# Splitting the keys with the queries in a four-layer transformer: three-part keys built on all 128 partitions, and sums moved within the attention layer

## The edit

The residual, middle and low parts of the keys are now computed on all 128 partitions together with those of the queries, and not on the 96 key rows alone. The keys are then put together from all three parts by three operations: a product of the high part with a 0/1 column plus a second column that holds the ones of the extra rows, plus the middle part times a column, plus the low part times a column. Before, one operation on 96 rows gave them out of residual and middle part. GpSimd no longer fills the rows of ones. The keys of chunk 0 are made behind the first residual of chunk 1. The last chunk's residual stands ahead of all steps (it was in step -6), its low part in step -5 and its keys in step -4 (both were in step 2). The division by the sums stands 7 steps into the next group of heads instead of 10. The two Hadamard sums stand at steps 4 and 7 of the last group instead of 6 and 8, and the folds begin at step 2 instead of 6.

```diff
--- before.py
+++ after.py
@@ -105,7 +105,8 @@
     c["hadamard"] = h.astype(f)
     c["group64"] = (i[:, None] // 64 == i[None, :] // 64).astype(f)
     p = np.where(i < SROWS, i % PARTS, -1)
-    c["krow"] = np.stack([-f(1) * (p >= 3), -f(1) * (p == 5), (i >= SROWS) & (i % 2 == 1)], 1).astype(f)
+    c["krow"] = np.stack([(p >= 0) & (p < 3), (i >= SROWS) & (i < SROWS + MROWS), (p == 3) | (p == 4), p == 5,
+                          (i >= SROWS) & (i % 2 == 1)], 1).astype(f)
     inv = (1.0 / 10000.0 ** (np.arange(0, 64, 2, dtype=f) / f(64))).astype(f)
     ang = np.arange(T, dtype=f)[:, None] * inv[None, :]
     cos, sin = np.cos(ang).astype(f), np.sin(ang).astype(f)
@@ -812,14 +813,14 @@
             l1_residual(k, dve, 0, 1)
             normed(len(EARLY) - 1)
     l1_low(k, dve, 0)
-    l1_keys(k, dve, 0)
     l1_residual(k, dve, 1, 0)
+    l1_keys(k, dve, st, 0)
     l1_residual(k, dve, 1, 1)
     l1_low(k, dve, 1)
-    l1_keys(k, dve, 1)
+    l1_keys(k, dve, st, 1)
     l1_residual(k, dve, 2, 0)
     l1_low(k, dve, 2)
-    l1_keys(k, dve, 2)
+    l1_keys(k, dve, st, 2)
 
 
 
@@ -839,7 +840,7 @@
 ROWS_OF_HIGH, ROWS_OF_MID, ROWS_OF_LOW = (0, 3, 5), (1, 4), (2,)
 
 
-PAIRS1, INVERSE1, ROWS1, SPREAD1, NORMED1 = 8, 2, 3, 4, 10
+PAIRS1, INVERSE1, ROWS1, SPREAD1, NORMED1 = 8, 2, 3, 4, 7
 
 
 class Plan1:
@@ -918,8 +919,8 @@
 HIGHS1 = [(1, 2), (4, 5), (7, 7), (9, 9)]
 VALUES1 = [3, 6, 8, 10]
 RES1 = [2, 4, 5, 6]
-HADAMARD_AT1 = {P1.first[NI1 - 1] + 6: 0, P1.first[NI1 - 1] + 8: 1}
-FOLD_FROM1 = P1.first[NI1 - 1] + 6
+HADAMARD_AT1 = {P1.first[NI1 - 1] + 4: 0, P1.first[NI1 - 1] + 7: 1}
+FOLD_FROM1 = P1.first[NI1 - 1] + 2
 BIAS1_AT = {P1.first[8 + c] + 5: c for c in range(NC)}
 
 
@@ -960,7 +961,8 @@
     a.mk = take([P, P])
     a.mqb = take([P, P], BF16)
     a.mkb = take([P, P], BF16)
-    a.krow = take([P, 3])
+    a.krow = take([P, 5])
+    a.kpart = take([P, 2, CH], BF16)
     a.NM = take([P, 2, TPC, G1])
     a.MA = take([P, 2, 2, TPC, G1])
     a.Mr = take([P, TPC, G1])
@@ -1130,7 +1132,7 @@
         if c >= 2:
             act.wait_ge(a.prj, VALUES1[c - 2])
         act.activation(a.VT[SROWS:P, c % 2, :], PS[SROWS:P, first + banks - 1, :], ACT.Identity,
-                       bias=a.krow[SROWS:P, 2:3]).then_inc(a.vt, 1)
+                       bias=a.krow[SROWS:P, 4:5]).then_inc(a.vt, 1)
     act.activation(a.hb[c][:, part, :], PS[:, first:first + banks, :], ACT.Copy).then_inc(a.ev, 1)
 
 
@@ -1144,8 +1146,7 @@
 def l1_middle(k, act, c):
     a = k.l1
     act.wait_ge(a.res, RES1[c])
-    act.activation(a.mb[c][:, 0:2, :], a.r1[:, 0:2, :], ACT.Copy)
-    act.activation(a.mb[c][0:SROWS, 2, :], a.r1[0:SROWS, 2, :], ACT.Copy).then_inc(a.mid, 1)
+    act.activation(a.mb[c], a.r1, ACT.Copy).then_inc(a.mid, 1)
 
 
 def l1_residual(k, dve, c, half):
@@ -1154,36 +1155,34 @@
     dve.wait_ge(a.ev, HIGHS1[c][half])
     if c >= 1 and half == 0:
         dve.wait_ge(a.mid, c)
-        dve.wait_ge(a.low, 2 * c)
+        dve.wait_ge(a.low, 2 * c - 1)
     first = 6 if c < 2 else 4 * (c - 2)
-    kbank = first if c < 2 else first + 2
-    if half == 0:
-        last = dve.tensor_tensor(a.r1[:, 0:2, :], PS[:, first:first + 2, :], a.hb[c][:, 0:2, :], ALU.subtract)
-    if half == 1 or c >= 2:
-        last = dve.scalar_tensor_tensor(a.r1[0:SROWS, 2, :], a.hb[c][0:SROWS, 2, :], a.krow[0:SROWS, 0:1],
-                                        PS[0:SROWS, kbank, :], ALU.mult, ALU.add)
-    last.then_inc(a.res, 1)
+    part, banks = (slice(0, 2), 2) if c < 2 and half == 0 else (slice(2, 3), 1) if c < 2 else (slice(0, 3), 3)
+    dve.tensor_tensor(a.r1[:, part, :], PS[:, first:first + banks, :], a.hb[c][:, part, :], ALU.subtract).then_inc(a.res, 1)
 
 
 def l1_low(k, dve, c):
     a = k.l1
     dve.wait_ge(a.mid, c + 1)
     dve.wait_ge(a.res, RES1[c])
-    dve.tensor_tensor(a.lb[c][:, 0:2, :], a.r1[:, 0:2, :], a.mb[c][:, 0:2, :], ALU.subtract).then_inc(a.low, 1)
-
-
-def l1_keys(k, dve, c):
+    dve.tensor_tensor(a.lb[c], a.r1, a.mb[c], ALU.subtract).then_inc(a.low, 1)
+
+
+def l1_keys(k, dve, st, c):
     a = k.l1
-    dve.scalar_tensor_tensor(a.KS[0:SROWS, CH * c:CH * (c + 1)], a.mb[c][0:SROWS, 2, :], a.krow[0:SROWS, 1:2],
-                             a.r1[0:SROWS, 2, :], ALU.mult, ALU.add).then_inc(a.low, 1)
+    if c >= 1:
+        dve.wait_ge(a.low, 2 * c)
+    st.link(dve.tensor_scalar(a.kpart[:, 0, :], a.hb[c][:, 2, :], a.krow[:, 0:1], a.krow[:, 1:2], ALU.mult, ALU.add))
+    st.link(dve.scalar_tensor_tensor(a.kpart[:, 1, :], a.mb[c][:, 2, :], a.krow[:, 2:3], a.kpart[:, 0, :],
+                                     ALU.mult, ALU.add))
+    dve.wait_ge(a.low, 2 * c + 1)
+    dve.scalar_tensor_tensor(a.KS[:, CH * c:CH * (c + 1)], a.lb[c][:, 2, :], a.krow[:, 3:4], a.kpart[:, 1, :],
+                             ALU.mult, ALU.add).then_inc(a.low, 1)
 
 
 def l1_set(k, pool, st):
     a = k.l1
     pool.memset(a.VT[0:SROWS, :, :], 0.0).then_inc(a.z, 1)
-    pool.wait_ge(k.l0.rs_p, NC)
-    pool.memset(a.KS[SROWS:P, :], 1.0).then_inc(a.z, 1)
-    pool.wait_ge(a.z, 2)
     pool.wait_ge(a.ld, L1_LOADS)
     pool.tensor_copy(a.mqb, a.mq).then_inc(a.z, 1)
     pool.tensor_copy(a.mkb, a.mk).then_inc(a.z, 1)
@@ -1198,7 +1197,7 @@
     flat = PS[:, :, :].rearrange("p b n -> p (b n)")
     pe.wait_ge(a.res, RES1[2])
     pe.wait_ge(a.ev, VALUES1[2])
-    pe.wait_ge(a.z, 4)
+    pe.wait_ge(a.z, 3)
 
     def unit(u):
         i, t, h0, nh, kc0, nkc, n = P1.units[u]
@@ -1433,14 +1432,14 @@
             dve.wait_ge(a.mrow, 16 * (i - 1))
         dve.tensor_copy(a.MT[0:MROWS * G1, i % 2, :], PSb[0:MROWS * G1, 2 * (x % 2), 0:CH]).then_inc(a.m1, 1)
 
+    l1_residual(k, dve, LAST1, 0)
     for n in P1.steps:
         if n in P1.mt_at:
             maxima_rows(P1.mt_at[n])
-        if n == FIRST1 + 1:
-            l1_residual(k, dve, LAST1, 0)
-        if n == FIRST1 + 9:
+        if n == FIRST1 + 2:
             l1_low(k, dve, LAST1)
-            l1_keys(k, dve, LAST1)
+        if n == FIRST1 + 3:
+            l1_keys(k, dve, st, LAST1)
         for u in P1.units_at[n]:
             unit(u)
             if u in P1.last_unit and P1.units[u][0] >= 8:
```

## The program it belongs to

```python
q = (x @ Wq).reshape(Bsz, Tlen, H, D)
k = x @ Wk
v = x @ Wv
scores = jnp.einsum('bihd,bjd->bhij', q, k) / jnp.sqrt(jnp.float32(D))
...
scores = jnp.where(causal, scores, -jnp.inf)
attn = jax.nn.softmax(scores, axis=-1)
out = jnp.einsum('bhij,bjd->bihd', attn, v).reshape(Bsz, Tlen, C)
return out @ Wo + bo
...
x = _layernorm(x + _L1_attn_ref(x, L1_attn_Wq, L1_attn_Wk, L1_attn_Wv, L1_attn_Wo, L1_attn_bo), axis=-1)
x = _layernorm(x + _L1_ffn_ref(x, L1_ffn_SU_ug, L1_ffn_SU_dp, L1_ffn_Wscale_ug, L1_ffn_Wscale_dp, L1_ffn_W_up, L1_ffn_W_gate, L1_ffn_W_down), axis=-1)
```

## Baseline

| | |
|---|---|
| time, median of 3 runs | 1589.32 us (1588.53 to 1589.51) |
| the profiled execution's own time | 1589.51 us |
| its span in the profile | 1587.7 us |
| TensorE busy | 1509.0 us (95%) |
| VectorE busy | 1033.7 us (65%) |
| ScalarE busy | 780.5 us (49%) |
| GpSimd busy | 362.7 us (23%) |
| chain that ended last, by engine | PE 80%, DVE 12%, ACT 3%, issue 3%, POOL 1% |
| the maxima (L1403, VectorE) | 326.8 us busy in 320 instructions, 4% of the chain |

### One profiled run, no edit

The page is one execution under the profiler, slowest core; times in us unless marked ns, Lnnn a source line. Parts: engine busy times, 40 slices in busy tenths (PEclk is TensorE's granted clock), DMA queues, the critical chain, the costliest instruction groups (busy, mean ns, idle before and its releaser), DMA issues.

```text
span 1587.7 us, 35631 instructions
## 1 busy us (share of the span) xinstructions
PE 1509.0 (95%) x14908; PEld 944.1 (59%) x14908; DVE 1033.7 (65%) x1866; ACT 780.5 (49%) x1801; POOL 362.7 (23%) x404
## 2 busy tenths in 40 slices
PE   7999889999999999899999989999999999999998
PEld 4667455444444444445666647777777777764556
DVE  4678678888898875624436965367787778842223
ACT  2431447777768887231111254377767677641110
POOL 2322000001000004100000044344555555630000
PEclk9999889999999999999999999999999999999999
DMA  6000231000000003100000040000000020000000
GB/s 195 2 2 8 80 87 21 13 10 10 14 3 14 3 13 116 61 2 19 1 0 0 1 133 1 7 1 8 1 8 1 1 91 1 2 0 1 14 14 27
DMA packets 31822, 39.05 MB, mean 25 GB/s; under 512 B 7531, under 2 KB 26606, under 8 KB 31150
## 3 DMA queue, kind: packets, MB, share of 16 engines
q1 hardware_dynamic: 31662, 36.77, 8.0%
HBM read 23.79 MB, written 2.10 MB: 16 GB/s over the span
## 4 chain that ended last, share of the span: by engine, by line
PE 80%; DVE 12%; ACT 3%; issue 3%; POOL 1%; DMA 0%; SPq 0%; POOLq 0%; ACTq 0%; DVEq 0%
PE PS L1264 7%; PE PS L1494 7%; PE PS L1500 7%; PE PS L1219 7%; PE PS L1523 7%; PE PS L2743 6%; PE PS L1250 6%; DVE arena L1403 4%; PE PS L2250 4%; PE PS L2730 3%; PE PS L2708 3%; PE PS L2573 2%; PE PS L340 2%; PE PS L2220 2%; PE PS L2589 2%
## 5 line engine op out<-in xcount | busy, mean ns | idle before, releaser
L1333 ACT ACTIVATE arena<-PS 128x512 f32<-128x512 f32 (+3 forms) x640 | 313.7, 534 | 119.7 <-PE PS L1254 57.5
L1403 DVE TENSOR_REDUCE arena<-PS 128x1 f32<-128x1024 f32 (+7 forms) x320 | 326.8, 1059 | 56.5 <-PE PS L1222 40.6
L1250 PE MATMUL PS<-arena 99*32 99x512 bf16 (+3 forms) x2560 | 210.8, 350 | 1.4 <-ACT arena L1333 1.0
L1219 PE MATMUL PS<-arena 96*32 96x512 bf16 (+3 forms) x2560 | 184.2, 356 | 18.1 <-DVE arena L1403 17.1
L1264 PE MATMUL PS<-arena 128*32 128x512 f32 (+3 forms) x1280 | 148.2, 536 | 2.2 <-ACT arena L1339 1.4
L191 POOL TENSOR_TENSOR rstd<-ve,mhalf 128x4 f32<-128x4 f32 x31 | 31.7, 1022 | 503.7 <-DVE ve L219 503.6
L2894 ACT ACTIVATE arena<-arena 128x128 f32<-128x128 f32 x256 | 122.7, 485 | 0.0
L1494 PE MATMUL PS<-XT,arena 128*128 128x512 f32 x256 | 120.4, 592 | 0.9 <-DVE arena L1731 0.9
L2743 PE MATMUL PS<-arena 128*128 128x256 f32 x512 | 121.0, 379 | 0.2
L1500 PE MATMUL PS<-XT,arena 128*128 128x512 f32 x256 | 120.3, 592 | 0.0
L1219 PEld LDWEIGHTS PS<-arena 96*32 96x32 bf16 x2560 | 64.1, 98 | 94.2 <-DVE arena L1403 42.8
(11 more groups left out here) (251 smaller groups left out, 2694.7 us busy)
## 6 DMA issues: line engine op xcount, KB each, us to landing
arena<-arena SPq DMA_DIRECT2D x79, 128.0 KB, 2.4
XT<-in_L_attn_xT SPq DMA_DIRECT2D x4, 512.0 KB, 7.4
X<-in_L_attn_x SPq DMA_DIRECT2D x4, 512.0 KB, 9.3
arena<-in_L_attn_out_w SPq DMA_DIRECT2D x1, 2048.0 KB, 8.2
out<-X SPq DMA_DIRECT2D x3, 512.0 KB, 3.0
arena<-in_dmask SPq DMA_DIRECT2D x1, 1024.0 KB, 5.7
arena<-in_L_ffn_W_up SPq DMA_DIRECT2D x1, 1024.0 KB, 5.1
arena<-in_L_ffn_W_gate SPq DMA_DIRECT2D x1, 1024.0 KB, 7.5
```

What stands on the lines that cost most here:

```text
L1219: last = pe.matmul(flat[p, o:o + w], q[:, p], a.KS[0:SROWS, CH * kc:CH * kc + w], start=True, stop=kc < c)
L1250: last = pe.matmul(PS[p, b, lo:CH], keys[:, p], a.QS[0:rows, G1 * g + r, CH * c + lo:CH * (c + 1)], start=True, stop=j < TPC * c)
L1333: act.activation(a.PB[:, n % 3, r, lo:CH], PS[:, 4 + x % 3, lo:CH], ACT.Exp, scale=D0 ** -0.5).then_inc(a.e2, 1)
L1403: dve.tensor_reduce(dst, src, AX.X, ALU.max, negate=True).then_inc(a.m1, 1)
```

## On the chip

The edit cost 0.93% of the run time.

The changed kernel took 1603.41 us (median of 4 runs, 1603.03 to 1605.0) against 1589.01 us: 14.4 us slower, ratio 1.0093 (95% interval 1.0076 to 1.011).

The account below looks back on a forecast made before the run. VectorE was taken to set the pace in the split and first maxima, and late loads to hold the layer's end. 1589.3 + 3.6 + 1.4 = 1594.3 us, between 1590.5 and 1598.5 us; slower 73%.

Parts of the forecast that it names:

- a step that was set to zero: Second attention layer: the earlier normalisation by the softmax sums, claimed to be off the path, with no term in the sum.
- The wider split and the three-operation keys: Split and first maxima of the second attention layer: chunks 2 and 3 lose about 1.8 us each, 3.6 us together.
- its way to no loss: Earlier sums end the layer about 2 us sooner, part of the front hides in short waits: about 1590.5 us; within 0.2% 22%.
- The end of the layer: Second attention layer's end: late folds delay the second chunk, sums finished earlier help the third; balance +1.4 us.
- The hold: End of the layer: folds and Hadamard sums need loads issued last at 607.75 us, so cannot start before 616.3 us.
- the second chunk's normalisation: End of the layer: takes 7.46 us beside folds, ends near 633 us, while TensorE wants it at 630.84 us.
- the four folds: End of the layer, on GpSimd: 2304 columns each, 10.6 us together, holding the second chunk's root until about 628 us.
- the two terms that were priced: 3.6 us for split and keys before the first maxima, and +1.4 us for the end of the layer.

## Afterwards

### Why the prediction was wrong

The forecast was slower, by 5.0 us to 1594.3 us, at most 1598.5 us. The kernel took 1603.41 us, 14.4 us more than before. The direction held; the size did not, because a step that was set to zero holds the largest term.

**The main cause: the product with the inverted sums waits for a DMA.** The prediction said that the earlier normalisation (the multiplication of the attention output by the inverse of the softmax sums, moved from step 10 to step 7) is off the path. It is on it. The product needs the inverses spread over the partitions, by two DMAs of 128 KB each whose last data is there 10.7 us after the second is issued. At step 10 VectorE came to the product at 265.3 us, some 5 us behind the landing. At step 7 it comes 3.2 us ahead of it and stands idle, twice, while the maxima that TensorE needs drained stand behind it in the same program. The same instructions of the two traces move apart by 7.3 us there. With this one number changed the old kernel took 1596.58 instead of 1589.61 us, 7.0 us more; with it put back, the changed kernel took 1594.08 us, only 4.5 us above the old one, so that it takes 9.9 of the 14.4 us. That it is the landing and not the place was shown by cutting the second DMA to 32 of 512 columns with the product left at step 7 of the old kernel: 1587.77 us, no loss. At step 8, where VectorE arrives just as the data does (258.9 and 258.8 us), there was none either: 1586.22 us. The interval of the 7.0 us is 5.2 to 9.9 us, and by the intervals of the two differences behind them the 9.9 us are known to some 3 us; whether the move costs more inside the change than alone stays open.

What I had missed was in the trace of before. The profile's page gives 2.4 us to landing for the group of 79 such DMAs, and I took the spread for one of these. But the median is taken over those whose landing is known, and the spread is not among them: in the view of DMAs from 248 to 262 us its row has no time to landing. The same view, in 40 slices, shows a transfer of another kind:

```profile
DMA  0002003222222222223222232222213110000010
GB/s 23 0 0 64 18 12 35 23 23 23 23 23 23 23 23 23 29 23 70 23 47 53 35 35 23 23 23 23 23 23 70 23 23 12 0 0 0 0 23 0
...
arena<-arena SPq DMA_DIRECT2D x2, 128.0 KB
```

Only two to three tenths of the 16 DMA engines are busy for some 10 us, at 23 GB/s, where the weight loads at 610 us run at about 400 GB/s. This agrees with the Trainium skill, DMA: Bandwidth & Descriptors, section "Why a DMA increments its semaphore by 16 and not by 1": a DMA is split over the largest number of engines, up to 16, that divides the slowest dimension of both of its sides. Here the source has 4 rows, each repeated 16 times, so by that rule 4 engines carry each DMA. The trace agrees: for the kernel before it records four data landings for each of the two, the last 10.8 us after the second was issued.

**Behind it: the clock.** VectorE waits 6.3 us at the first two products, and TensorE 5.8 us for the maxima behind them, against 0.4 us in the old kernel. After the second wait TensorE's granted clock was 0.57 for 4 us (290 to 294 us), at 1.2 GHz for most of it and at 2.4 GHz before and after. That is some 1.7 us more, by an estimate from these figures. The prediction had no term for what an empty TensorE costs beyond the wait itself. The clock does not fall behind each such wait: with the product alone moved to step 7 it fell behind the first (0.68 from 262 to 266 us) and not behind the second, in the changed kernel the other way round.

**The wider split and the three-operation keys.** The prediction put 3.6 us on them, 1.8 us for each of the last two chunks. By the rows it is less: the low part grew from 1.23 to 1.76 us, the keys from 0.74 us to 0.41 + 0.75 + 0.75 us, and the joined residual gave back 0.2 us (1.75 us for 1.22 + 0.73 us), which is 1.5 us a chunk and 3.0 us together. The kernel with only this part of the change, the earlier split of the last chunk included, took 1.7 us more than the old one (interval 0.2 to 3.2 us), and in its trace 2.5 us are there when the first group of heads is evacuated. So 0.6 us of the term were mis-sized; that the rest hid in VectorE's short waits, which the forecast did not allow for in these two chunks and only its way to no loss did, would fit but is not shown, as the interval holds 3.0 us too. What the earlier split of the last chunk does by itself was not measured. The profiled execution of the full change shows 3.7 us there, with a low clock for 3.4 us more than in the other trace: one execution's number, not the size of the work.

**The end of the layer.** The prediction saw folds and Hadamard sums held until 616.3 us by the loads and forecast +1.4 us. The hold is real: in the kernel after, GpSimd waits 10.09 us for the loads and VectorE starts its sums in the same moment, and beside the larger folds a sum takes 3.46 us instead of 2.18 us. With the wider keys and this move the kernel took 4.5 us more than the old one, and with the wider keys alone 1.7 us more, so it costs 2.8 us, double the forecast in the medians. By the intervals that is known to some 2 us, but the traces of these two kernels say the same: from the fifteenth group of heads to the last 47.7 us with the move and 44.5 us without. Sums and folds were only moved together, so the share of each is not shown. The link was another one, too. The prediction had TensorE wait for the second chunk's normalisation; in the trace it waits 2.87 us for that chunk's residual sum, which stands behind the Hadamard sums on VectorE and frees the banks that TensorE writes next, and afterwards no longer for the normalisation, for which it waited 1.4 us in the old kernel. Behind this wait too the clock fell, to 0.63 for 4 us. The prediction followed the data (sum, variance, norm, transpose) and left out the reuse of the banks. Its sizes were off as well: the four folds took 13.1 us instead of 10.6 us, and the normalisation beside them 3.0 us instead of 7.46 us. The way to no loss, sums that end the layer 2 us sooner, did not come.

**What remains.** With the product put back the changed kernel took 1594.08 us, next to the forecast of 1594.3 us. That closeness is in part luck: of the two terms that were priced one was 1.9 us too high and the other 1.4 us too low.

1.6 us of the 15.0 us between the two profiled executions arise in the first 20 us, where the change does nothing: the clock of TensorE was low for 3.4 us there, and the same offset (1.4 to 1.9 us) is in some of the other kernels' executions and not in others. 1.7, 2.8 and 9.9 us add up to the 14.4 us by construction, as each is a difference between measured kernels.

### What to carry to other kernels

Before a consumer of a DMA is moved ahead in an engine's program, take the landing time of that very DMA, not the median of its group (which may leave it out), and compare it with the moment at which the engine will arrive: idle time of zero at the consumer says only that there was slack, not how much. Engines with a fixed order pass one late operand on to all that stands behind it, banks included. Where a slow DMA shares a queue with a small urgent one, keep the urgent one ahead of it.

### What the runs showed of the hardware

- Two copies between partitions of 128 KB each, from 4 source rows each and issued one behind the other, ran at 23 GB/s together; the last data was there 10.7 us after the second was issued. Those of the group whose landing is known have a median of 2.4 us.
- A 12 KB DMA took 2.2 us ahead of these copies in the kernel before; issued 0.3 us behind them in the same queue it took 10.07 us. The Trainium skill, DMA: Bandwidth & Descriptors, section "Queues, rings and completion order", says that each engine takes what is in its ring in order; the trace agrees, as the last data of the small DMA and that of the copies landed together (259.04 and 259.05 us).
- Where TensorE waited 2.67 and 2.87 us (up to 290.5 and 637.6 us of the changed kernel), its granted clock was 0.57 and 0.63 for the next 4 us. Behind another wait of 2.64 us (up to 267.5 us) it stayed at 1.00.
- The granted clock of TensorE differs between executions in code that is the same. In the split and first maxima it was low for 20 us in one trace and for 10 us in another of the same program up to there, which made 1.4 us. A single pair of traces can't resolve a term of 2 us in such a stretch.
